# Product-key layers: mark and threshold leave VectorE, all four head pairs are added on GpSimd, and the norm joins the layer's block

## What was changed

1. The norm is no block of its own. Its instructions stand at the head of the layer's engine lists. TensorE turns all 16 tiles, then projects tile 0. ScalarE copies the first group of four tiles, reads the similarities of tile 0, and then copies the other groups.
2. `find_not_best` goes. GpSimd subtracts the best key's similarity (`below`) ahead of the candidate sums, and ScalarE makes the mark from it with Sign (`mark_below`).
3. The threshold's maximum with zero and factor go to ScalarE as one Relu (`read_least`), behind `read_sims` in step h = 6. `find_rest` stands one mask earlier on VectorE, and mask 0 of the next tile waits for `least_ready`.
4. Heads 6 and 7 are a pair on GpSimd too, the first thing in its next period. A tile has four `combine` steps.
5. `halved` holds two tiles. GpSimd adds each tile to x (`add`), 128x128. The last tile's `weight` is on VectorE.

```diff
+        n_ = Norm(k, ctx, RMS_EPS)
...
@@ add_candidates (GpSimd)
                 pool.wait_ge(best_ready.sem, best_ready.at(i + 1))
+                nc.gpsimd.tensor_tensor(not_best[:], sims[:, :, 1, :], best[:, :, 1, 0:1].to_broadcast([P, PK_H, PK_K]),
+                                        ALU.subtract).then_inc(below.sem, 1)
...
+            def add(i, odd):
+                pool.wait_ge(product_out.sem, product_out.at(i + 1))
+                xs = k.x[:, bass.ds(i, 1), :].rearrange("p t d -> p (t d)")
+                nc.gpsimd.tensor_tensor(xs, xs, halved[:, odd, :], ALU.add).then_inc(added.sem, 1)
...
@@ period (GpSimd)
+                if not first:
+                    pair(i - 1, 3)
                 if not last:
                     add_candidates(i + 1, 1 - odd)
                 pair(i, 0)
...
+                if not first and not second_tile:
+                    add(i - 2, odd)
...
@@ period (TensorE)
                     if h == 1:
-                        if not first:
-                            combine_head(i - 1, PK_H - 1)
                         if not last:
                             turn(i + 1, 1)
                     if h == 2:
+                        if not first:
+                            combine_pair(i - 1, 3)
                         hide(i, odd, 0)
...
                     if h == 6:
-                        combine_head(i, PK_H - 2)
...
@@ ScalarE
+            def mark_below(i):
+                act.wait_ge(below.sem, below.at(i + 1))
+                nc.scalar.activation(not_best[:], not_best[:], ACT.Sign, scale=-1.0).then_inc(second.sem, 1)
+
+            def read_least(i, odd):
+                act.wait_ge(rest_found.sem, rest_found.at(i + 1))
+                nc.scalar.activation(least2[:, odd, :], top[:, :, PK_TOP - 1], ACT.Relu, scale=PK_UNDER).then_inc(least_ready.sem, 1)
...
+                    if h == 2 and not last:
+                        mark_below(i + 1)
                     if h + 2 < PK_H:
                         read_sums(i, h + 2)
...
-                        if not first:
-                            read_added(i - 1)
+                    if h == 2 and not first:
+                        read_added(i - 1)
...
+                    if h == 6:
+                        if ahead:
+                            read_sims(i + 2, odd)
+                        if not last:
+                            read_least(i + 1, 1 - odd)
...
@@ mask (VectorE)
-                if since(i, 1) and h in (0, 2, 4, 7):
-                    dve.wait_ge(combined.sem, combined.at((PK_PAIRS + 1) * (i - 1) + {0: 1, 2: 3, 4: 4, 7: 5}[h]))
+                if since(i, 1) and h % 2 == 0:
+                    dve.wait_ge(combined.sem, combined.at(PK_PAIRS * (i - 1) + h // 2 + 1))
+                if h == 0:
+                    dve.wait_ge(least_ready.sem, least_ready.at(i + 1))
...
@@ period (VectorE)
                     if h == 1:
                         find_best(i + 1, 1 - odd, UPPER)
-                        find_not_best(i + 1, 1 - odd)
                     if h == 3:
                         find_top(i + 1, LOWER)
                     if h == 4:
                         find_top(i + 1, UPPER)
+                        leave_top_out(LOWER)
                     if h == 5:
-                        leave_top_out(LOWER)
+                        leave_top_out(UPPER)
                     if h == 6:
-                        leave_top_out(UPPER)
-                    if h == 7:
-                        find_rest(1 - odd)
+                        find_rest()
...
-            dve.wait_ge(product_out.sem, product_out.at(NT))
-            nc.vector.tensor_tensor(k.x[:], k.x[:], halved[:], ALU.add)
+            dve.wait_ge(added_out.sem, added_out.at(NT))
+            dve.wait_ge(gelu.sem, gelu.at(2 * NT))
+            dve.wait_ge(product.sem, product.at(NT - 1))
+            nc.vector.tensor_tensor(weights[:], added_sb[:], gelus[:, 1, :], ALU.mult).then_inc(weighted.sem, 1)
```

More of the change, by code:

```diff
@@ L383, in product_key_ffn @@
     nc = k.nc
[L384 removed]
     names = ("pk_tile_in", "pk_sim", "pk_sim_out", "pk_sim_high", "pk_sim_low", "pk_sim_t", "pk_sim_t_out", "pk_best",
              "pk_second", "pk_cand", "pk_sums", "pk_sums_out", "pk_masked", "pk_paired", "pk_combined", "pk_added_out",
[L387 removed]
+             "pk_hidden", "pk_gelu", "pk_weighted", "pk_product", "pk_product_out", "pk_rest", "pk_least",
+             "pk_added", "pk_below")
     (tile_in, sim, sim_out, sim_high, sim_low, sim_t, sim_t_out, best_ready, second, cand_ready, sums, sums_out, masked,
[L389 removed]
+     paired, combined, added_out, hidden, gelu, weighted, product, product_out, rest_found,
+     least_ready, added, below) = [k.counter(n) for n in names]
     NCH = PK_E // P
@@ L479, in _ @@
             split_low(1, 1)
+            pool.wait_ge(n_.copied.sem, n_.copied.at(NG))
             period(0, 0, first=True)
+            period(1, 1, second_tile=True)
             with pool.Fori(0, NT // 2 - 2) as j:
-                for i, odd in ((2 * j + 1, 1), (2 * j + 2, 0)):
+                for i, odd in ((2 * j + 2, 0), (2 * j + 3, 1)):
                     period(i, odd)
-            period(NT - 3, 1)
             period(NT - 2, 0, ahead=False)
             period(NT - 1, 1, last=True, ahead=False)
-            weight(NT - 1, 1)
+            pair(NT - 1, 3)
+            add(NT - 2, 0)
+            add(NT - 1, 1)
         @block.tensor
@@ L679, in period @@
                         read_hidden(i, odd, 1)
-                    if h == 6 and ahead:
-                        read_sims(i + 2, odd)
+                    if h == 6:
[3 more added lines that the diff above has]
+                            read_least(i + 1, 1 - odd)
+            n_.scales(act)
+            n_.copy_turned(act, 0)
             read_sims(0, 0)
+            for g in range(1, NG):
+                n_.copy_turned(act, g)
             read_turned(0, 0, 0)
             read_turned(0, 0, 1)
+            mark_below(0)
             read_sims(1, 1)
+            read_least(0, 0)
             read_sums(0, 0)
@@ L780, in _ @@
             leave_top_out(UPPER)
-            find_rest(0)
+            find_rest()
             period(0, 0)
```

65 lines of the change are left out of this document (32 added, 33 removed).

## The computation

```python
x_norm = x * rsqrt(mean(x * x) + EPS) * norm_w
q = (x_norm @ wq).reshape(B, T, 8, 2, 128)              # 8 heads, 2 halves of a key
sim = einsum('bthpd,hkpd->pbthk', q, keys)              # 32 keys in each half
s1, i1 = top_k(sim[0], 16); s2, i2 = top_k(sim[1], 16)
all_scores = (s1[..., :, None] + s2[..., None, :])      # 16 x 16 sums
final_scores, pk = top_k(all_scores, 16)
hidden = gelu(einsum('btd,bthkd->bthk', x_norm, expert_down[final_idx]))
out = einsum('bthk,bthkd->btd', hidden * relu(final_scores), expert_up[final_idx])
x = x + 0.5 * out
```

## Baseline

| | |
|---|---|
| median of 3 runs | 2453.39 us (2450.37 to 2457.32) |
| profiled execution, its time | 2456.22 us |
| its span, first to last instruction | 2454.5 us |
| first product-key stage | 22.8 to 351.2 us of the span |
| second product-key stage | 573.0 to 904.8 us |
| busy in the span: TensorE, VectorE, ScalarE, GpSimd | 82%, 70%, 50%, 39% |

### Its profile

One profiled execution on the slowest core, in us unless ns is written; L12 is line 12 of the kernel. 1 busy time (PEld: TensorE's weight loads), 2 busy tenths in 40 slices (PEclk: granted clock), 3 DMA queues, 4 the chain that ended last, 5 costly groups with the idle time before them and its releaser, 6 DMA issues. The chain is left out here.

```text
span 2454.5 us, 37984 instructions
## 1 busy us (share of the span) xinstructions
PE 2011.2 (82%) x12080; PEld 1580.7 (64%) x12111; DVE 1712.1 (70%) x4503; ACT 1223.6 (50%) x2262; POOL 968.4 (39%) x841
## 2 busy tenths in 40 slices
PE   4788859995888869985998998987994669999745
PEld 3666656663666667873786787666883457777634
DVE  5999963447999967667766766666666656776575
ACT  3666646663666656542555554324552235665321
POOL 4677751002677746541454554001552321111013
PEclk9999989996999989996999899998997869999877
DMA  3000010000000000001000000000000000000000
GB/s 112 1 0 0 0 16 1 0 0 1 1 0 0 0 1 1 1 5 53 3 1 1 1 1 14 14 0 9 1 1 1 0 27 1 2 1 3 18 0 17
DMA packets 15357, 18.90 MB, mean 8 GB/s; under 512 B 2112, under 2 KB 12928, under 8 KB 15104
## 3 DMA queue, kind: packets, MB, share of 16 engines
q1 hardware_dynamic: 15232, 17.35, 2.4%
HBM read 16.30 MB, written 1.05 MB: 7 GB/s over the span
## 5 line engine op out<-in xcount | busy, mean ns | idle before, releaser
L952 POOL TENSOR_TENSOR unit_hid_low<-unit_hid,unit_hid_high 128x512 fp32r<-128x512 f32 x272 | 351.9, 1294 | 328.4 <-ACT unit_hid_high L1130 327.9
L749 DVE SCALAR_TENSOR_TENSOR pk_chosen<-bank,pk_least,pk_sums 128x1024 f32<-128x1024 f32 x256 | 325.1, 1277 | 40.6 <-ACT pk_sums L647 23.3
L647 ACT COPY pk_sums<-bank 128x1024 f32<-128x1024 f32 x256 | 258.5, 1015 | 178.4 <-PE bank L533 173.0
L533 PE MATMUL bank<-pk_pick,pk_sim_both 128*128 128x512 f32 x512 | 196.0, 466 | 105.3 <-DVE pk_chosen L749 104.4
L452 POOL TENSOR_TENSOR pk_chosen<-pk_chosen 128x1024 f32<-128x1024 f32 x96 | 226.7, 2376 | 7.6 <-DVE pk_chosen L749 7.6
L1005 PE MATMUL bank<-unit_x_high,units_high 128*128 128x512 f32 x544 | 219.0, 403 | 0.0
L1006 PE MATMUL bank<-unit_x_low,units_high 128*128 128x512 f32 x544 | 218.2, 401 | 0.0
L1007 PE MATMUL bank<-unit_x_high,units_low 128*128 128x512 f32 x544 | 217.7, 400 | 0.0
L1130 ACT CAST unit_hid_high<-unit_hid 128x512 fp32r<-128x512 f32 x272 | 166.9, 614 | 40.4 <-DVE unit_hid L1260 20.1
L533 PEld LDWEIGHTS bank<-pk_pick,pk_sim_both 128*128 128x128 f32 x512 | 81.7, 199 | 159.7 <-DVE pk_chosen L749 149.7
L540 PE MATMUL bank<-ident,pk_chosen 128*128 128x128 f32 x1280 | 174.2, 282 | 1.3 <-DVE pk_chosen L749 1.3
(11 more groups left out here) (393 smaller groups left out, 4812.2 us busy)
## 6 DMA issues: line engine op xcount, KB each, us to landing
raw<-in_geglu_units SPq DMA_DIRECT2D x3, 774.0 KB, 6.2
raw<-in_swiglu_units SPq DMA_DIRECT2D x3, 768.0 KB, 7.0
dh_w<-in_de_w SPq DMA_DIRECT2D x1, 1024.0 KB, 6.4
out_x<-x_res SPq DMA_DIRECT2D x1, 1024.0 KB, 5.1
raw<-in_geglu_units SPq DMA_DIRECT2D x1, 967.5 KB, 10.5
raw<-in_swiglu_units SPq DMA_DIRECT2D x1, 960.0 KB, 10.3
pk_down<-in_pk_downT SPq DMA_DIRECT2D x1, 512.0 KB, 5.1
pk_up<-in_pk_up SPq DMA_DIRECT2D x1, 512.0 KB, 6.3
```

The costliest lines, as they stand in the source:

```text
L533: ins = nc.tensor.matmul(sums_ps[:, 2 * b + e, :], both[:, odd, h, :], pk.pick[:, e * PK_K // 2:(e + 1) * PK_K // 2, :].rearrange("p i j - ...
L647: nc.scalar.copy(sums_sb[:, b, :].rearrange("p (e n) -> p e n", e=2), sums_ps[:, 2 * b:2 * b + 2, :]).then_inc(sums_out.sem, 1)
L749: nc.vector.scalar_tensor_tensor(chosen[:, h, :].rearrange("p (e n) -> p e n", e=2), sums_ps[:, 2 * b:2 * b + 2, :], least2[:, odd, h:h + ...
L952: nc.gpsimd.tensor_tensor(hid_low[:, i % HB, :], hid[:, i % HB, :], hid_high[:, i % HB, :].bitcast(FP32), ALU.subtract).then_inc(hidden.se ...
```

## Timing with the edit

Faster: a run takes 0.99% less time than it did.

| | before | after |
|---|---|---|
| median | 2453.7 us | 2428.39 us (2426.76 to 2429.95, 4 runs) |
| span of the profiled execution | 2454.5 us | 2425.2 us |
| busy: TensorE, VectorE, ScalarE, GpSimd | 82, 70, 50, 39% | 81, 69, 51, 44% |

The ratio of the times is 0.9901, with a 95% interval from 0.9886 to 0.9917: about 25 us, 1% faster. The forecast was 2425 us, its range 2412 to 2444.

The account below looks back on a forecast made before the run. VectorE was taken to bound the two product-key stages. Periods 24 us, clock 4.5 and stage ends 0.6 gave 29 us off the profiled 2456.2, 2427 us; the median, 2.8 us lower, was forecast at 2425, range 2412 to 2444.

Parts of the forecast that it names:

- What bounds, and the removed work: Product-key stages: VectorE bounds, busy 17.28 of 18.19 us a tile; without mark and threshold its period leaves 16.3 us.
- The ring: VectorE search, ScalarE threshold, VectorE best keys, GpSimd candidates: waits once around set the period, 17.6 us instead of 18.4.
- C + 10.0: Next tile's mask 0 on VectorE starts 10.0 us after C, the time at which candidates are ready.
- GpSimd's sum: GpSimd's work per tile period rises from 13.68 to 16.8 us, 17.0 with seams, above VectorE's 16.3.
- The clock: TensorE's low clock after idling at the first mask: shorter gaps save 0 to 9 us, half taken, 4.5.
- The ends: Head and end of each product-key stage: +0.5 us and -0.8 us, together -0.3 a stage, -0.6 in all.
- The barrier: Head of each product-key stage: TensorE's 1.26 us wait behind the norm's barrier goes, -1.2 us.
- The sum: Whole kernel: 24 us from periods, 4.5 from TensorE's clock, 0.6 from stage heads and ends, 29 us gained.
- A: Rival: GpSimd becomes the bound in the product-key stages, 18.1 us a period, 10 us gained, 2444 us; chance 0.14.
- B: Rival: ScalarE's mark comes late under TensorE's low clock, 19.5 us a period, 25 us slower, 2479 us; chance 0.05.
- C: Rival: VectorE's removed work turns fully into waits, 18.3 us a period, 3 us gained, 2450 us; chance 0.07.
- D: Rival: threshold in time, faster candidates, GpSimd's 17.0 us bounds; at most 51 us gained, likelier 2412 us; chance 0.06.

Follow-up runs that it names:

- The late mark: Changed kernel with the mark on ScalarE moved behind the copy of head 4's sums: 2456.01 us, ratio 1.0004.
- the single heads: Changed kernel with heads 6 and 7 turned singly on TensorE, leaving GpSimd three pairs a tile: 2421.12 us, ratio 0.9863.
- the version with the threshold first: Changed kernel with the threshold's Relu ahead of the two readings of the similarities on ScalarE: 2419.05 us, ratio 0.9868.
- the best version: Changed kernel with the mark on VectorE, last two heads turned singly, and the Relu ahead of the similarity readings: 2392.5 us, ratio 0.9754.

## Afterwards

### Why the prediction was right, and where its terms were off

- **What bounds, and the removed work.** Right. The bound was VectorE. 1.52 us of its work went, but only 0.7 us of the period at full clock (18.4 to 17.7), because 0.8 us of idle time came. The two forecast waits (0.5 and 0.8 us) and 0.25 ahead of mask 2 are new, and the idle time that stood ahead of mask 0 before (0.7 in a loop turn, else 0.3) went into the first of them.
- **The ring.** Forecast 17.6 us, measured 17.70. The late mark (+1.05 us for 1.1 us of wait), the single heads (no change with 2.38 us less on GpSimd) and the mark on VectorE (shorter though VectorE does more) show that it is the ring, not a sum of work. Its parts: from the candidates to mask 0 forecast C + 10.0, measured 118.51 - 108.26 = 10.25; mask 0 to best keys 3.99, measured 104.72 - 100.74 = 3.98; best keys to candidates 3.5, measured 108.21 - 104.72 = 3.49. The missing 0.25 us is ahead of mask 4: the prediction took the 0.23 us of wait there off, and it stayed (109.19). The 0.1 us for semaphores made up for part of it. What the ring theory did not have is the second ring through GpSimd's split and pair 3, which the version with the threshold first ran into.
- **GpSimd's sum.** Forecast 17.0 with seams, measured 16.8 to 16.9. The residual took 0.45, not 0.35 us.
- **The clock.** Half of 9 us was taken, between 0 and 9. The means say (18.57 - 17.71) + (18.80 - 17.68), times 15: 29.7 us, where the ring alone, 30 x (18.4 - 17.7), is 21: the other 8.7 us is the clock, nearly all. The products that fill the wait in the old kernel shortened its periods by 8.9 us. TensorE's longest idle time in a middle period is now 1.24 us. That this has to be under the forecast 1.5 is not shown: with the mark on VectorE it is 1.7 to 1.8 us, and the granted clock of the middle periods is 1.00 as well. In the kernel before, periods with 1.9 to 2.0 us came out both ways. The step was right in kind and mis-sized by half, and the ring's 0.1 us a period (3 us) made up for much of it.
- **The ends.** This term failed. It had -1.6 us for the two ends and +1.0 for the heads; measured were +2.2 and +0.6. Its parts add up to 24.6 us, not to the 24.9 that stands there; measured to the end of the residual were 26.0 and 27.5 us. In stage 1 pair 3 ended 17.9 us after the mask, not 17.2 (GpSimd waited 2.45 us for the added heads), the product took 3.78 us instead of 3.56, and each of the other steps about 0.1 us more. In stage 2 pair 3 ended after 18.5 us, and the last turns ran at the low clock (1.97 us for eight turns where stage 1 has 1.09):

```profile
868.79 1.97 PE L564 MATMUL bank<-ident,pk_chosen 128*128 128x128 f32 x8 [1.62 <-POOL pk_chosen L463]
873.12 3.78 PE L583 MATMUL bank<-pk_up,pk_weights 128*128 128x128 f32 x16 [2.36 <-DVE pk_weights L828]
```

The runs with single heads show that the pair is what lengthens this end.
- **The barrier.** 1.2 us a stage was taken for the joined norm. With the norm apart the head of the stage is 2.0 and 1.7 us longer in the profiled execution, so the term was too small. The medians, 0.6 us apart, can't show it.
- **The sum.** 24 + 4.5 + 0.6 = 29 us forecast, 29.3 us between the profiled spans. The single terms were off by 3 (ring), 4 (clock) and 3 us (ends), in different directions, and 2.4 us came from outside the two stages, so a good part of this closeness is luck. Between the medians it is 25.3 us.
- **Rivals.** A (GpSimd's sum as the bound) was seen in no run: where GpSimd's work is 16.8 of 17.57 us, in the version with the threshold first, a second ring through GpSimd sets the period. But the fourth pair that A argued against gains nothing within a period, and in that version it lengthens the ring. B was seen in the version with the threshold on VectorE. C and D did not occur; half of D's mechanism, a threshold in time, is the 2419 us run.

### What to carry to other kernels

Draw the ring before you count an engine's work: what each engine waits for from the other, once around. Work that is moved off the busiest engine onto a link of that ring can lose (the mark: 14 us between the medians, 9 of them inside the two stages), and work left on the busiest engine inside one of its waits can be free. After each step the next longest path takes over, and it may be another ring. So a change made of several moves should be taken apart again: here the same idea without two of its moves (the mark off VectorE, the fourth pair), and with the threshold moved up, is 36 us faster than the whole (30 inside the two stages). When two medians are a few microseconds apart, compare the stages that the edit touches: stages with the same code differed by up to 9 us between the profiled executions.

### What the runs showed of the hardware that was not expected

- A float32 product of 128x128 into PSUM shows as two records in this trace (28 for 14 products, 3.29 us), while a turn of 128x128 shows as one (eight for 128x1024, 1.03 us).
- 7 products that nobody reads, some 1.7 us a tile of pure filling, made the old kernel 10 us faster (2443.4 against 2453.5 us), because the clock no longer fell behind TensorE's wait of about 2 us. In the version with 2.46 us of wait at that place two of three periods are long.
- VectorE's 128x8 threshold, 0.17 us alone, took 0.77 and 0.92 us beside GpSimd's operations and ended within 0.04 us of GpSimd's end both times. Its own 0.17 us does not come on top of that end. Why is open.
- The 0.43 us of VectorE's loop turn, in every second period before (18.19 and 18.62), shrank to 0.09 in the change (17.77 and 17.68), which fits a turn that lies inside the wait for the threshold. It is absent in the best version too (all middle periods are 16.90 to 16.93 us), which has no wait there. Why was not tried.
